# A layer-norm, projection and outer-product kernel: emptying PSUM by ScalarE, a transposed product, and a shorter root

## The chip, the cores and the metric

The kernel runs on one core of one Trainium2 chip. The metric is the device time of one execution in microseconds (us). The core has TensorE (PE, matrix products, results in PSUM), VectorE (DVE), ScalarE (ACT), GpSimd (POOL) and SyncE (SP, which here issues most DMA transfers). Each engine works through its own instructions in order and waits on semaphores that other engines raise.

## The reference

The input x is 512 x 512 tokens of 128 channels in float32. One layer is computed, in two parts:

```python
xn = (x - mean(x)) / sqrt(var(x) + 1e-6)                 # over the 128 channels
a  = sigmoid((xn @ Wa1 + ba1) * (xn @ Wa2 + ba2))         # 16 channels
b  = sigmoid((xn @ Wb1 + bb1) * (xn @ Wb2 + bb2))
g  = sigmoid(xn @ Wg + bg)                                # 128 channels
z  = einsum('ikc,jkc->ijc', a, b)
x  = x + g * ((layernorm(z) * ln2_g + ln2_b) @ Wz + bz)      # z: layer norm over its 16 channels
t  = layernorm(x)
# 64 experts, softmax of the gate logits over all tokens, for each expert; each expert takes its
# 8 best tokens, pools them, runs a two-layer gelu network and adds its weighted output to them
```

## The kernel before

The tokens are worked off in 256 groups of 8 tiles of 128 tokens (GT = 8, half a group HT = 4). There are two passes and a tail. Between the passes all engines meet at a barrier (`first_over`).

**First pass** (`body1` of each engine; a loop of NCHUNK = 16 chunks of U1 = 16 groups, which all engines but TensorE run as a hardware loop, the first two chunks written out; TensorE's is written out whole). For group n:

- SP (L399 to L418) loads x into one of 8 buffers, when TensorE has transposed the group that was there; it stores the gates of group n-10, and now and then a piece of a transposed (`at_out`).
- VectorE (L827 to L917) takes the statistics of the 8 tiles (`bn_stats`, L855). Once per pair of groups it works off a chain of 16 operations of 16 columns (`norm_op`, L803): the variance (`spread_op`), an inverse square root from a bit trick and two polynomial steps (`root_op`, nine operations), and scale and shift. The chain of pair b starts in the even iteration 2b+2, its operations placed one by one between the statistics, and ends with operations 13, 14 and 15 in the odd iteration 2b+3 (L867, L874, L879), where `norm_ready` is raised (L825). Most operations wait for the one before by a semaphore, `chain1`. VectorE also normalizes the last tile of each group (L904) and makes the products described below.
- POOL (L509 to L522) waits for `norm_ready` and normalizes the other 7 tiles of each group in place (x times scale plus shift, L518).
- TensorE (L1290 to L1327) transposes the tiles of group n (L1306), and between them projects those of group n-1 (L1309) with `w_all`, 64 columns for a and b and 128 for the gate, into PSUM, half a group in two banks. Before it writes a half it waits until the product of that half of the group before has been made (`prod_ready`, L1303).
- ScalarE (L640 to L669) takes, per half, the sigmoid of the gate columns (L652), copies the first 32 projected columns out of PSUM (`p1`, L655), and copies the transposed tiles out (L660). Then it takes the sigmoid of the finished products of group n-2 (L668), reading them with a step of 32 words.
- VectorE's `product` (L842) multiplies the second 32 columns, still in PSUM, by `p1`, per half group: half 1 of group n-7 at the head of an iteration, half 0 of group n-6 in its middle. This is what frees the PSUM banks.

The order on VectorE is written out by hand:

```python
                    product(n - 7, u - 7, 1)                     # L859
                            chain(0, 1)                          # L865, even iterations
                    product(n - 6, u - 6, 0)                     # L886, after four statistics
                        chain(12)                                # L909, even: last
```

**Second pass** (`body2`, 256 groups): z is made column by column on TensorE and centred on VectorE (`take_z`), POOL adds up sums and squares, `zfin_op` (L935) finishes the statistics of a slab of 256 columns with 13 operations that include `root_op`; then per group TensorE makes `make_h` (with `w_z`), VectorE gates it (L999), POOL adds x (L584, L586), VectorE takes the statistics (L1029) and, per pair of groups, a chain of 13 operations (`root2_op`, L962; CH2 = 13). Operations 10, 11 and 12 of it stand at the end of the iteration, one behind the other (L1081 to L1083).

**Tail**: the experts on the chosen tokens. Line numbers below are those of this kernel.

## Time and profile before

| | |
|---|---|
| three runs, median (range) | 3085.29 us (3081.78 to 3092.1) |
| profiled execution, its own time | 3084.8 us |
| its span, first to last instruction | 3083.1 us |
| first pass, from the trace | to about 1195 us |
| second pass | about 1260 to 2950 us |
| VectorE busy | 2589.4 us (84%) |
| TensorE busy | 2505.4 us (81%) |
| POOL busy | 1748.8 us (57%) |
| ScalarE busy | 1354.6 us (44%) |
| DMA, mean | 248 GB/s |

Busy times are sums over instructions of the time in which an engine executed. Instructions of one engine overlap a little: the next one starts before the last has written its result. So what an instruction costs on a full engine is the time from its start to the start of the next, which is less than its own duration. A wait's releaser is inferred from semaphores and can be wrong.

### The profile page before, as it was taken

Reading aid. Unit: us, or ns where it says so; the run is one execution under the profiler, and the core shown is the slowest. Engines: PE = TensorE matmul, PEld = TensorE weight load, DVE = VectorE, ACT = ScalarE, POOL = GpSimd, SP = SyncE. Lnnn points to the kernel's source line nnn. Section 1 sums busy time; section 2 is a strip of 40 time slices with the busy share of each in tenths; the row PEclk is TensorE's granted clock in tenths of the full one; section 3 lists DMA queues with packets and bytes.
Section 4 is the critical chain, followed back from the end, with each engine's and each line's share of the span. In section 5 each row is a group of like instructions: output and inputs, shape, how many; then the busy total and the mean of one; then the engine's idle time right before and its main releaser. Section 6 shows DMA issues by size and latency. Waiting matters only on the chain. (4 is left out here: it accounts for less than half of the span.)

```text
span 3083.1 us, 75376 instructions
## 1 busy us (share of the span) xinstructions
PE 2505.4 (81%) x16595; PEld 2079.9 (67%) x16595; DVE 2589.4 (84%) x10539; ACT 1354.6 (44%) x3008; POOL 1748.8 (57%) x2714
## 2 busy tenths in 40 slices
PE   5888888888888886788988888888888888877726
PEld 4777777777777775576776767667767666756514
DVE  6888888888888882699999998898999999998951
ACT  3766666666666663233333333333333333333310
POOL 4766666666666663565555555555555555544420
PEclk9999999999999998899999999999999989898957
DMA  4888888878887774687887877777777767788806
GB/s 157 256 253 247 254 248 247 253 248 251 247 250 251 250 243 148 204 280 257 272 279 255 278 270 247 242 255 260 267 257 270 264 237 269 258 289 319 319 31 222
DMA packets 276120, 763.25 MB, mean 248 GB/s; under 512 B 45563, under 2 KB 78781, under 8 KB 275645
## 3 DMA queue, kind: packets, MB, share of 16 engines
q1 hardware_dynamic: 246844, 739.94, 72.3%
q10 hardware_dynamic: 28416, 19.09, 2.1%
q8 instruction: 104, 1.70, 0.2%
q14 instruction: 244, 1.99, 0.2%
q0 software_dynamic: 512, 0.53, 0.1%
HBM read 471.74 MB, written 287.70 MB: 246 GB/s over the span
## 5 line engine op out<-in xcount | busy, mean ns | idle before, releaser
L518 POOL TENSOR_SCALAR arena<-arena 128x128 f32<-128x128 f32 x1792 | 776.3, 449 | 391.5 <-DVE arena L825 391.5
L1309 PE MATMUL psum<-w_all,arena 128*128 128x192 f32 x4096 | 913.4, 328 | 0.1
L1306 PE MATMUL psum<-ident,arena 128*128 128x128 f32 x2048 | 566.9, 277 | 180.5 <-DVE arena L849 159.9
L584 POOL TENSOR_TENSOR arena<-arena 128x512 f32<-128x512 f32 x256 | 324.3, 1267 | 679.0 <-DVE arena L999 450.3
L1309 PEld LDWEIGHTS psum<-w_all,arena 128*128 128x128 f32 x4096 | 627.8, 194 | 36.2 <-ACT arena L660 0.4
L711 ACT ACTIVATE arena<-psum 128x1024 f32<-128x1024 f32 x256 | 261.9, 1023 | 885.6 <-PE psum L1379 876.5
L855 DVE BATCH_NORM_STATS2 arena<-arena 128x6 f32<-128x128 f32 x2048 | 532.8, 282 | 1.7
L1029 DVE BATCH_NORM_STATS2 arena<-arena 128x6 f32<-128x128 f32 x2048 | 505.2, 282 | 11.2 <-POOL arena L586 8.9
L1379 PE MATMUL psum<-w_exp,arena 128*128 128x64 f32 x4096 | 510.0, 280 | 0.0
L1379 PEld LDWEIGHTS psum<-w_exp,arena 128*128 128x128 f32 x4096 | 504.9, 201 | 0.0
L652 ACT ACTIVATE arena<-psum 128x512 f32<-128x512 f32 x512 | 305.8, 597 | 357.5 <-PE psum L1309 351.9
L1306 PEld LDWEIGHTS psum<-ident,arena 128*128 128x128 f32 x2048 | 288.1, 141 | 253.8 <-issue 181.0
L1351 PE MATMUL psum<-w_z,arena 64*128 64x512 f32 x1024 | 307.0, 678 | 64.4 <-DVE arena L999 62.8
L999 DVE TENSOR_TENSOR arena<-psum,arena 128x512 f32<-128x512 f32 x512 | 328.0, 683 | 30.5 <-issue 17.1
L586 POOL TENSOR_TENSOR arena<-arena 128x512 f32<-128x512 f32 x256 | 324.0, 1266 | 0.0
L660 ACT ACTIVATE arena<-psum 128x512 f32<-128x512 f32 x512 | 310.2, 606 | 23.7 <-PE psum L1306 23.7
L1408 PE MATMUL psum<-ident,arena 128*128 128x128 f32 x1024 | 171.7, 294 | 155.1 <-ACT psum L720 155.0
L1372 PE MATMUL psum<-ident,arena 128*128 128x128 f32 x2048 | 293.7, 291 | 1.2 <-POOL arena L586 1.2
L1338 PEld LDWEIGHTS psum<-b_flat,arena 128*128 128x128 f32 x1024 | 193.2, 199 | 149.8 <-issue 116.6
L1408 PEld LDWEIGHTS psum<-ident,arena 128*128 128x128 f32 x1024 | 125.6, 150 | 248.8 <-issue 238.3
L1338 PE MATMUL psum<-b_flat,arena 128*128 (+1 forms) x1024 | 266.6, 406 | 31.8 <-DMA arena<-aT_dram 26.0
L1372 PEld LDWEIGHTS psum<-ident,arena 128*128 128x128 f32 x2048 | 256.1, 152 | 4.8 <-POOL arena L586 2.3
(187 smaller groups left out, 3123.2 us busy)
## 6 DMA issues: line engine op xcount, KB each, us to landing
arena<-in_x_dram SPq DMA_DIRECT2D x512, 512.0 KB, 4.5
gate_dram<-arena SPq DMA_DIRECT2D x256, 512.0 KB, 4.8
arena<-gate_dram SPq DMA_DIRECT2D x256, 512.0 KB, 5.8
out_dram<-arena SPq DMA_DIRECT2D x256, 512.0 KB, 3.1
arena<-aT_dram SPq DMA_DIRECT2D x128, 256.0 KB, 5.2
aT_dram<-arena SPq DMA_DIRECT2D x64, 256.0 KB, 3.1
b_flat<-in_L_ffn_weight_dram ACTq DMA_DIRECT2D x64, 256.0 KB, 5.5
b_flat<-in_L_ffn_weight_dram SPq DMA_DIRECT2D x32, 512.0 KB, 11.3
```

What stands on the lines that cost most here:

```text
L518: norm = G.tensor_scalar(x_in[:, s, t], x_in[:, s, t], norm1[:, par, 0, i + t:i + t + 1], norm1[:, par, 1, i + t:i + t + 1], ALU.mult, ALU ...
L584: G.tensor_tensor(yg[:, s, 0:HT], yg[:, s, 0:HT], xg[:, s, 0:HT], ALU.add)
L586: G.tensor_tensor(yg[:, s, HT:GT], yg[:, s, HT:GT], xg[:, s, HT:GT], ALU.add).then_inc(y_ready, 1)
L660: A.activation(xT1[:, half], psum[:, half, :], ACT.Copy).then_inc(xt_ready, 1)
L855: last = V.bn_stats(st1[:, u // 2 % 2, u % 2 * GT + t], x_in[:, u % NX1, t])
L999: V.tensor_tensor(tiles, psum[:, half, :], tiles, ALU.mult).then_inc(done, 1)
L1029: last = V.bn_stats(st2[:, u // 2 % 2, u % 2 * GT + t], yg[:, u % NX, t])
L1306: xt = PE.transpose(psum[:, half, t * P:(t + 1) * P], x_in[:, u % NX1, half * HT + t], ident[:, :])
L1309: pr = PE.matmul(psum[:, 2 + 2 * half + t // 2, at:at + 4 * C + CZ], xT1[:, half, t * P:(t + 1) * P], w_all[:, :], start=True, stop=True)
L1338: last = PE.matmul(psum[:, bank, 0:SLAB], at_in[:, slot, k], ba_all[:, k, c, z_cols(slab)], start=(k == 0), stop=(k == KB - 1))
L1372: last = PE.transpose(psum[:, 2 + t // HT, t % HT * P:(t % HT + 1) * P], yg[:, v % NX, t], ident[:, :])
L1379: last = PE.matmul(psum[:, 4 + v % 2, t * E:(t + 1) * E], yT[:, t * P:(t + 1) * P], w_exp[:, :], start=True, stop=True)
```

## The change

The change has these parts.

1. ScalarE copies all 64 projected columns of a half out of PSUM, into a new buffer `proj` (two groups deep). TensorE's wait before it overwrites a bank is for this copy (`p1_ready`).
2. VectorE makes one product per group, of group n-7, in the middle of the iteration, from `proj` alone (SBUF). It writes it transposed, so that ScalarE's last sigmoid reads in order. There is one buffer for the product instead of two. ScalarE waits for the whole product.
3. A tile is normalized as (x - mean) times scale; the chain makes the mean with one operation and needs no shift. The "+1" of the shift moves into ScalarE's copy of the transposed tiles (`bias=1.0`).
4. The root is a bit trick and a quartic in two quadratic factors: eight operations for nine, in all three places where it is used. The first pass's chain is 13 operations (CH1 counts all but the last), all in the even iteration; CH2 and CH3 become 12.
5. To make room, `w_z` is made in a setup buffer, parked in DRAM by ScalarE, and loaded again by SP at the head of the second pass; TensorE waits for it before its first use.

```diff
-SEED_GAIN = 0.703952253
...
+ROOT_A = (-2.0 * 1.68908173, 1.68908173 ** 2 + 0.69757253 ** 2)
+ROOT_B = (-2.0 * 0.35966216, 0.35966216 ** 2 + 0.97660152 ** 2)
...
-CH1 = 15
-CH2 = 13
-CH3 = 13
+CH1 = 12
+CH2 = 12
+CH3 = 12
...
-        p1 = carve(2, HT, 2 * C)
-        prod = carve(2, GT, 2 * C)
+        proj = carve(2, GT, 4 * C)
+        prod = carve(2 * C, GT)
...
+            sp.dma_start(w_z, w_z_dram).then_inc(w_z_back, 16)
             for n in range(3):
                 if n < 2:
                     sp.dma_start(yg[:, n], gate_dram[n]).then_inc(g_loaded[n], 16)
...
-                                               norm1[:, par, 1, i + t:i + t + 1], ALU.mult, ALU.add)
+                        norm = G.tensor_scalar(x_in[:, s, t], x_in[:, s, t], norm1[:, par, 1, i + t:i + t + 1],
+                                               norm1[:, par, 0, i + t:i + t + 1], ALU.subtract, ALU.mult)
...
+            act.wait_ge(weights_ready, 1)
+            act.dma_start(w_z_dram, w_z_made).then_inc(w_z_parked, 16)
...
-                            since(act, prod_ready, 2 * (m - 1) + half + 1)
-                            A.activation(p1[:, half].rearrange("p (b t) c -> p b t c", b=2),
-                                         banks[:, :, :, 0:2 * C], ACT.Copy).then_inc(p1_ready, 1)
+                            if half == 0:
+                                since(act, prod_ready, m - 1)
+                            A.activation(proj[:, v % 2, half * HT:(half + 1) * HT].rearrange("p (b t) c -> p b t c", b=2),
+                                         banks[:, :, :, 0:4 * C], ACT.Copy).then_inc(p1_ready, 1)
...
-                            A.activation(xT1[:, half], psum[:, half, :], ACT.Copy).then_inc(xt_ready, 1)
+                            A.activation(xT1[:, half], psum[:, half, :], ACT.Copy, bias=1.0).then_inc(xt_ready, 1)
...
-                        act.wait_ge(prod_ready, 2 * m + 2)
+                        act.wait_ge(prod_ready, m + 1)
...
-                                     prod[:, v % 2].rearrange("p t (w c) -> p w c t", w=2), ACT.Sigmoid).then_inc(ab_ready, 1)
+                                     prod.rearrange("p (w c) t -> p w c t", w=2), ACT.Sigmoid).then_inc(ab_ready, 1)
...
                 if i == 3:
-                    return V.scalar_tensor_tensor(t, t, -1.0, v, ALU.mult, ALU.mult)
+                    return V.tensor_tensor(t, t, v, ALU.mult)
                 if i == 4:
-                    return V.scalar_tensor_tensor(y, t, SEED_STEP, y, ALU.add, ALU.mult)
+                    return V.scalar_tensor_tensor(q, t, ROOT_A[0], t, ALU.add, ALU.mult)
                 if i == 5:
-                    return V.tensor_tensor(t, y, y, ALU.mult)
+                    return V.scalar_tensor_tensor(t, t, ROOT_B[0], t, ALU.add, ALU.mult)
                 if i == 6:
-                    return V.scalar_tensor_tensor(t, t, SEED_GAIN ** 2, v, ALU.mult, ALU.mult)
-                if i == 7:
-                    return V.scalar_tensor_tensor(t, t, -10.0 / 3.0, t, ALU.add, ALU.mult)
-                return V.scalar_tensor_tensor(y, t, 5.0, y, ALU.add, ALU.mult)
+                    return V.scalar_tensor_tensor(y, q, ROOT_A[1], y, ALU.add, ALU.mult)
+                return V.scalar_tensor_tensor(y, t, ROOT_B[1], y, ALU.add, ALU.mult)
...
-                    def product(m, v, half):
+                    def product(m, v):
                         if valid(m):
-                            dve.wait_ge(p1_ready, 2 * m + half + 1)
-                            since(dve, ab_ready, m - 1)
+                            dve.wait_ge(p1_ready, 2 * m + 2)
+                            since(dve, ab_ready, m)
                             dve.sem_inc(dve_gate, 1)
...
+                            V.tensor_tensor(prod.rearrange("p w t -> p t w"), proj[:, v % 2, :, 2 * C:4 * C],
+                                            proj[:, v % 2, :, 0:2 * C], ALU.mult).then_inc(prod_ready, 1)
...
-                    product(n - 7, u - 7, 1)
-                    if chains:
-                        if even:
-                            dve.wait_ge(bn_done, 2 * b + 2)
-                            since(dve, xn_high, 2 * b - 2)
-                            dve.sem_inc(dve_gate, 1)
-                            chain(0, 1)
-                        else:
-                            chain(13)
+                    if chains and even:
+                        dve.wait_ge(bn_done, 2 * b + 2)
+                        since(dve, xn_high, 2 * b - 2)
+                        since(dve, xn_own, 2 * b - 2)
+                        dve.sem_inc(dve_gate, 1)
+                        chain(0, 1)
...
-                    product(n - 6, u - 6, 0)
+                    product(n - 7, u - 7)
...
                     chain(10)
                     chain(11)
-                    chain(12)
...
-                            since(pe, prod_ready, 2 * (m - 1) + half + 1)
+                            since(pe, p1_ready, 2 * (m - 1) + half + 1)
...
+            pe.wait_ge(w_z_back, 16)
             make_h(0)
```

## Rows read from the trace of the kernel before

**Rows 1.** Stretches: length, busy us (x count) of PE, PEld, DVE, ACT, POOL; PEclk, DMA, GB/s.

```profile
700.00:900.00 200.00, 169.19 (x1113) 149.84 (x1112) 170.25 (x855) 135.22 (x312) 134.16 (x311) 1.00 0.81 249
1400.00:1600.00 200.00, 175.22 (x1148) 140.86 (x1146) 190.46 (x672) 67.44 (x144) 113.48 (x106) 0.95 0.78 267
```

**Rows 2.** Waits from 400 to 1000 us: us in total, times, longest.

```profile
PE psum L1306 <- DVE arena L849: 86.9, 134, 1.7
DVE arena L849 <- ACT arena L655: 61.9, 67, 2.9
```

**Rows 3.** Groups of instructions from 400 to 1000 us, VectorE.

```profile
L855 DVE BATCH_NORM_STATS2 arena<-arena 128x6 f32<-128x128 f32 x1071 | 279.3, 282 | 1.0
...
L849 DVE TENSOR_TENSOR arena<-psum,arena 128x128 f32<-128x128 f32 x267 | 76.4, 286 | 64.4 <-ACT arena L655 61.9
...
L799 DVE SCALAR_TENSOR_TENSOR arena<-arena 128x16 f32<-128x16 f32 x67 | 18.3, 273 | 12.8 <-DVE arena L809 4.1
```

**Rows 4.** Timeline of the first pass: start us, us, engine line.

```profile
797.87 0.27 ACT L655 ACTIVATE arena<-psum 128x128 f32<-128x128 f32 x1
...
799.95 0.27 ACT L655 ACTIVATE arena<-psum 128x128 f32<-128x128 f32 x1
...
800.31 0.29 DVE L849 TENSOR_TENSOR arena<-psum,arena 128x128 f32<-128x128 f32 x1 [2.69 <-ACT arena L655]
...
806.09 0.29 DVE L855 BATCH_NORM_STATS2 arena<-arena 128x6 f32<-128x128 f32 x1
...
806.32 0.17 DVE L821 SCALAR_TENSOR_TENSOR arena<-arena 128x16 f32<-128x16 f32 x1
...
806.41 0.28 DVE L855 BATCH_NORM_STATS2 arena<-arena 128x6 f32<-128x128 f32 x1
...
807.12 0.27 DVE L849 TENSOR_TENSOR arena<-psum,arena 128x128 f32<-128x128 f32 x1
...
807.31 0.86 DVE L855 BATCH_NORM_STATS2 arena<-arena 128x6 f32<-128x128 f32 x4
...
808.70 0.27 ACT L655 ACTIVATE arena<-psum 128x128 f32<-128x128 f32 x1
...
809.15 0.29 DVE L849 TENSOR_TENSOR arena<-psum,arena 128x128 f32<-128x128 f32 x1 [0.73 <-ACT arena L655]
...
809.48 0.19 DVE L795 TENSOR_TENSOR arena<-arena 128x16 f32<-128x16 f32 x1
```

**Rows 5.** Lines one by one: min/median/max ns, first and last start.

```profile
L951 DVE TENSOR_TENSOR arena<-arena x8: 424/424/427, 1249.7 to 2693.9; 128x256 f32<-128x256 f32 x8
...
L1259 DVE COPY b_flat<-psum x2: 380/382/384, 3030.1 to 3030.3; 128x128 f32<-128x128 f32 x2
...
L1263 DVE COPY arena<-psum x1: 292/292/292, 3066.4 to 3066.4; 128x128 f32<-128x128 f32 x1
...
L668 ACT ACTIVATE b_flat<-arena x256: 631/666/682, 51.1 to 1180.4; 128x256 f32 x112, 128x256 f32<-128x256 f32 x16
...
L686 ACT ACTIVATE arena<-b_flat x120: 402/416/420, 1211.8 to 2687.1; 128x256 f32 x72, 128x256 f32<-128x256 f32 x48
```

**Rows 6.** Timeline at the change of passes, SP's queue.

```profile
1195.11 0.43 SPq L434 DMA_DIRECT2D arena<-in_x_dram  x1
```

**Rows 7.** Timeline of the second pass, the end of a chain.

```profile
1506.91 0.17 DVE L787 SCALAR_TENSOR_TENSOR arena<-arena 128x16 f32<-128x16 f32 x1
...
1507.24 0.18 DVE L789 SCALAR_TENSOR_TENSOR arena<-arena 128x16 f32<-128x16 f32 x1
...
1507.56 0.17 DVE L790 SCALAR_TENSOR_TENSOR arena<-arena 128x16 f32<-128x16 f32 x1
...
1507.81 1.29 DVE L999 TENSOR_TENSOR arena<-psum,arena 128x512 f32<-128x512 f32 x2
```

**Rows 8.** Groups of instructions from 1300 to 2900 us, VectorE.

```profile
L999 DVE TENSOR_TENSOR arena<-psum,arena 128x512 f32<-128x512 f32 x488 | 312.7, 683 | 27.1 <-issue 17.1 <-PE psum L1351 3.8
```

**Rows 9.** L795 from 1300 to 2900 us: min/median/max ns.

```profile
L795 DVE TENSOR_TENSOR arena<-arena x123: 167/404/1156, 1300.2 to 2897.2; 128x16 f32<-128x16 f32 x123
```

More of the change, by code:

```diff
@@ L25 @@
 SEED = 0x5F1FFFF9
-SEED_GAIN = 0.703952253
-SEED_STEP = 2.38924456
-STEP_GAIN = 0.375 * SEED_GAIN
-ROOT_UNIT = 1.0 / (ROOT_CZ * STEP_GAIN) ** 2
-UNIT = 1.0 / STEP_GAIN ** 2
+ROOT_GAIN = 0.76283453
+ROOT_A = (-2.0 * 1.68908173, 1.68908173 ** 2 + 0.69757253 ** 2)
+ROOT_B = (-2.0 * 0.35966216, 0.35966216 ** 2 + 0.97660152 ** 2)
+ROOT_UNIT = 1.0 / (ROOT_CZ * ROOT_GAIN) ** 2
+UNIT = 1.0 / ROOT_GAIN ** 2
 GT = 8
@@ L79, in build @@
     gate_dram = nc.dram_tensor("gate_dram", (NG, P, GT, CZ), F32, kind="Internal").ap()
+    w_z_dram = nc.dram_tensor("w_z_dram", (P, HT, CZ), F32, kind="Internal").ap()
     cand_dram = nc.dram_tensor("cand_dram", (P, NCH, K + 1), F32, kind="Internal").ap()
@@ L97, in build @@
         w_exp = sb("w_exp", [P, E])
-        w_z = sb("w_z", [P, HT, CZ])
         gate_b_col = sb("gate_b_col", [P, 1])
-        ARENA = 14928
+        ARENA = 15424
         arena = sb("arena", [P, ARENA])
@@ L159, in build @@
         tmp2 = carve(4, 2 * GT)
+        w_z = carve(HT, CZ)
         yroot = carve(2, 2 * GT)
@@ L227, in build @@
         weights_ready = sem("weights_ready")
+        w_z_parked = sem("w_z_parked")
+        w_z_back = sem("w_z_back")
         pool_gate = sem("pool_gate")
@@ L648, in body1 @@
                             act.wait_ge(proj_ready, 2 * m + half + 1)
+                            if isinstance(m, int) and m == 0 and half == 0:
+                                act.wait_ge(w_z_parked, 16)
                             if half == 0:
@@ L768, in _, with root_op @@
             for j in range(HT):
-                V.tensor_scalar(w_z[:, j, :], wz_fold, z_mask[:, j:j + 1], None, ALU.mult)
+                V.tensor_scalar(w_z_made[:, j, :], wz_fold, z_mask[:, j:j + 1], None, ALU.mult)
             V.drain().then_inc(weights_ready, 1)
-            def root_op(i, v, y, t):
+            def root_op(i, v, y, t, q):
                 if i == 0:
@@ L798, in spread_op @@
                 if i == 2:
-                    return V.scalar_tensor_tensor(tmp[:, 0], tmp[:, 0], ROOT_UNIT * CZ / 4.0, tmp[:, 0], ALU.mult, ALU.mult)
-                return V.scalar_tensor_tensor(tmp[:, 1], tmp[:, 1], ROOT_UNIT, tmp[:, 0], ALU.mult, ALU.add)
-            def norm_op(i, r, u, par, base):
-                st, y, shift = st1[:, par], norm1[:, par, 0], norm1[:, par, 1]
-                if i < 2:
-                    spread_op(i, st, tmp1, EPS_C).then_inc(chain1, 1)
-                elif i == 2:
-                    V.tensor_tensor(tmp1[:, 2], st[:, :, 1], st[:, :, 4], ALU.add).then_inc(chain1, 1)
-                elif i < 5:
+                    return V.scalar_tensor_tensor(tmp[:, square], tmp[:, 0], ROOT_UNIT * CZ / 4.0, tmp[:, 0], ALU.mult, ALU.mult)
@@ L811, in norm_op @@
+                return V.scalar_tensor_tensor(tmp[:, 1], tmp[:, 1], ROOT_UNIT, tmp[:, square], ALU.mult, ALU.add)
+            def norm_op(i, par, base):
+                st, y, mean = st1[:, par], norm1[:, par, 0], norm1[:, par, 1]
+                if i > 1:
                     dve.wait_ge(chain1, base + i)
                     dve.sem_inc(dve_gate, 1)
-                    spread_op(i - 1, st, tmp1, EPS_C).then_inc(chain1, 1)
-                elif i < 14:
-                    dve.wait_ge(chain1, base + i)
-                    dve.sem_inc(dve_gate, 1)
-                    root_op(i - 5, tmp1[:, 1], y, tmp1[:, 3]).then_inc(chain1, 1)
-                elif i == 14:
-                    dve.wait_ge(chain1, base + i)
-                    dve.sem_inc(dve_gate, 1)
-                    V.scalar_tensor_tensor(tmp1[:, 2], tmp1[:, 2], -0.5, y, ALU.mult, ALU.mult).then_inc(chain1, 1)
-                else:
-                    dve.wait_ge(chain1, base + i)
-                    dve.sem_inc(dve_gate, 1)
-                    V.tensor_scalar(shift, tmp1[:, 2], 1.0, None, ALU.add).then_inc(norm_ready, 1)
+                if i < 3:
+                    spread_op(i, st, tmp1, EPS_C, 2).then_inc(chain1, 1)
+                elif i == 3:
+                    V.scalar_tensor_tensor(mean, tmp1[:, 0], 0.5, st[:, :, 4], ALU.mult, ALU.add).then_inc(chain1, 1)
+                elif i == 4:
+                    spread_op(3, st, tmp1, EPS_C, 2).then_inc(chain1, 1)
+                else:
+                    root_op(i - 5, tmp1[:, 1], y, tmp1[:, 3], tmp1[:, 2]).then_inc(chain1 if i < 12 else norm_ready, 1)
@@ L872, in body1 @@
                         chain(2, 3)
-                    else:
-                        chain(14)
                     stats(1)
@@ L877, in body1 @@
                         chain(4)
-                    else:
-                        chain(15)
                     stats(2)
@@ L1351, in make_h @@
                     last = PE.matmul(psum[:, half, :], znT[rows, u // ZB % 2, u % ZB],
-                                     w_z[rows, :, :].rearrange("p t c -> p (t c)"), start=True, stop=True)
+                                     w_z[rows].rearrange("p t c -> p (t c)"), start=True, stop=True)
                 last.then_inc(h_psum, 1)
```

24 lines of the change are left out of this document (8 added, 16 removed).

## The prediction

> **What bounds the kernel now.** I read the stretches first. The first pass (to about 1195 us) and the second (from about 1260) look alike: in both VectorE has the largest busy share, 170.25 of 200 us in one and 190.46 of 200 in the other [rows 1]; the others have slack (TensorE 169.19 and 175.22 is the nearest), and the DMA share is 0.81 and 0.78. In the first pass 15% of VectorE is idle, so I went on to the waits: VectorE waits 61.9 us in 600 for ScalarE's copy at L655, 67 times, and TensorE waits 86.9 us for VectorE's product L849 [rows 2]. The two feed each other: the product reads PSUM and so frees the bank, TensorE may then project the next half group into it, ScalarE then makes the copy, and the next product needs that. The groups of lines give the period: 1071 statistics in 600 us at 16 to a pair of groups are 66.9 pairs, 8.96 us each [rows 3]; 256 groups make 128 pairs, of which 127 are counted as steady.
>
> Not all of the wait is that loop. The product at 800.31 follows 2.69 us of idleness that the view puts down to the copy at 799.95; counted through, its own half was copied at 797.87. It stands where VectorE's loop of 16 groups turns over, once in eight pairs, and the change leaves that turn. The common case is the product at 809.15: 0.73 us idle, its copy ran from 808.70 to 808.97 [rows 4]. So of 61.9/67 = 0.92 us per pair, 2.69/8 = 0.34 is the turn and **0.58 us is the loop through PSUM**. All else in VectorE's 8.96 us is its own issue, so what leaves VectorE there shortens the period.
>
> **The first pass, per pair.**
> (a) The wait, -0.58. ScalarE now empties the bank (both projections in one copy), and TensorE waits for that copy. The product of group g runs in VectorE's iteration g+7, two to three iterations after the copy. Next late is ScalarE: its last copy-out (L668) now waits for a product made later, with the next group's sigmoid and copies queued behind it and TensorE behind those. It is busy for 135.22 of 200 us [rows 1], so I cost this at nothing; the rival below has its price.
> (b) Four products leave. They are 286 ns each [rows 3], but they overlap their neighbours: from start to start 0.19 us (807.12 to 807.31), and 0.33 where the semaphore check stands too (809.15 to 809.48) [rows 4]. 3 x 0.20 + 0.33 = -0.93.
> (c) Three small operations leave (one of the root, the shift's two). An operation and a statistic together take 0.32 us (806.09 to 806.41), a statistic alone 0.20 (807.12 on, four in 0.86 with the tail of the last) [rows 4]: about 0.12 each, and less where it fills a gap. I take -0.30.
> (d) One more wait at the head of the chain, and POOL running beside one more of the chain's operations: while POOL normalizes, a small operation takes 0.27 us (L799 [rows 3]) against 0.17 (L821 [rows 4]). +0.10.
> (e) Two products of a whole group enter, and their price is in no row. Without any penalty: 128 more columns cost 424 - 286 = 138 ns (L951 [rows 5] against L849), so 0.19 + 0.14 = 0.33 us each, the lower end. But the result is written transposed, each element eight words after the last. The nearest VectorE row is L1259, 382 ns for 128 scattered elements where L1263 takes 292 for 128 in a row: +0.09, so +0.18 for 256. Another engine shows more: ScalarE's L668 reads 256 elements with a step and takes 666 ns, L686 416 without, +0.25 [rows 5]. I take +0.22, since L1259 is the same engine but has wider steps. Both inputs are now in SBUF, and POOL is running; I add 0.06, from nothing up to the 0.10 of (d). So 0.61 each, +1.22. Upper end: twice ScalarE's penalty and 0.10, 0.93 each.
> The Trainium skill (Vector Engine (DVE) Microarchitecture Reference, 5.2 Measured stream behaviour on trn2) speaks against the change: a destination that moves by 24 words each element runs at 2.50 ns per column instead of 1.05, while a hop of 4 KiB costs 1.71. By the first, my estimate is a product of 0.33 + 0.37 + 0.06 = 0.76 us and a kernel of 3022 us; by the second 0.56. L1259 here is at the second.
> Sum: -0.58 - 0.93 - 0.30 + 0.10 + 1.22 = -0.49 us, x 127 = **-62 us**. Period 8.47: TensorE (169.19/200 x 8.96 = 7.6 us per pair) and the DMA engines (0.81 x 8.96/8.47 = 0.86) stay under it.
>
> Moved at no cost: the tiles as (x - mean) times scale are one operation as before; the +1 sits in ScalarE's PSUM copy; L655's copy doubles but ScalarE has room; norm_ready now comes at the end of the even iteration, so POOL starts earlier, which also brings the first tile forward (-1 us at the start). ScalarE's parking of w_z waits for the setup, with nothing due on ScalarE before the first tile is transposed. Its reload is one DMA more on SP's queue ahead of the second pass's first loads: about 0.43 us of issue [rows 6], on the path, +0.5; TensorE needs it only for the first gate product, behind the 19 first columns of z.
>
> **The second pass.** The same chain runs once per two groups on an engine that is busy 95% of the time. After the last statistic its steps stand alone, each waiting for the one before: 1506.91, 1507.24, 1507.56, then L999 at 1507.81 [rows 7]. One step fewer is 0.32 us, 128 times, -41. VectorE's largest waits there are small (L999: 27.1 us in 1600 [rows 8]), but a faster VectorE meets them oftener: I take 85%, **-35 us**. The column statistics lose one 128x256 operation in eight slabs, 0.42 each (L951 [rows 5]), -3.
>
> Sum: -62 - 35 - 3 - 1 + 0.5 = about -100 on the profiled execution's 3084.8 us, which is the median (3085.3) within 0.5. Because the -35 is cautious and not more, I say 2983.
>
> **Rivals.**
> A, the transposed write is free: 0.33 a product, -1.05 x 127 = -133, second pass in full: 3084.8 - 133 - 41 - 4 = 2907. Against it: L1259 and L668. Chance 0.13.
> B, the write costs double what L668 shows: about 0.85 a product, the first pass gains nothing, 3084.8 - 39 = 3046. For it: L668 shows a penalty of 0.25 on another engine at a step of 32 words; against it: VectorE's own row. Chance 0.15.
> C, the change does not part TensorE from VectorE: ScalarE stands at L668 for the later product, TensorE waits for the copies behind it, and the wait of 0.58 comes back elsewhere: 2983 + 74 = 3057. For it: one product buffer instead of two, so product, L668 and next product follow each other. Against: from a product to the one that depends on it through ScalarE and TensorE lie three groups, some 12 us, with two groups of ScalarE (135.22/200 x 4.48 = 3.0 us each) to do. Chance 0.08.
> D, slower than before: the product, now with two SBUF inputs, is held by POOL's running operation. L795, of that kind, takes 167 ns at best in the second pass, 404 in the middle and 1156 at worst beside POOL's long additions [rows 9]. It decides from 1.01 us a product (127 x (2p - 1.71) = 39). With 0.33 + 0.25 + 0.62 = 1.20: +88 - 39, 3134. Against it: in the first pass POOL's operations are short and L799 loses 0.10. Chance 0.06.
> The Trainium skill (SBUF — State Buffer, Who interferes with whom) has this rule: a VectorE instruction with two SBUF inputs contends with a GpSimd instruction that reads SBUF, and the one that came later blocks fully. L795 agrees.
>
> **How the numbers follow.** Forecast 0.58, A 0.13, B 0.15, C 0.08, D 0.06. The forecast's own range is 2945 to 3020 (product 0.50 to 0.75). The whole range reaches towards A and takes in B: 2920 to 3050. A measurement tells 0.3%, 9 us, from no change. All cases but D are faster by more than that; for stalls that I do not see I give faster 0.86, same 0.06, slower 0.08.
>
> **What would show it.** In the changed trace: VectorE's idleness before the product gone but for the turns, TensorE waiting for ScalarE instead; the product's duration, 0.55 to 0.75 us; L668 nearer to 0.42 us as its input is now contiguous; the pair at about 8.5 us; three serial steps instead of four before L999. I am wrong if the product takes over 0.9 us, if VectorE waits at it for ScalarE, or if the second pass keeps its length although its chain is shorter.

## The result, and the profile after

The changed kernel is **slower**: 3318.24 us median of 4 runs (3313.15 to 3327.59) against 3086.93 us of before, ratio 1.0753 [1.0719, 1.0787] (in brackets the 95% interval). The forecast was 2983, faster. The profiled execution took 3313.15 us, its span 3311.4.

The stretches first, as in [rows 1]. The second pass begins about 1554 us now, so its stretch is a later one. Columns: length, busy us (x count) of PE, PEld, DVE, ACT, POOL; PEclk, DMA, GB/s.

```profile
700.00:900.00 200.00, 145.29 (x901) 120.04 (x900) 132.88 (x602) 110.39 (x252) 200.00 (x252) 1.00 0.65 203
...
1700.00:1900.00 200.00, 175.78 (x1199) 140.88 (x1198) 192.55 (x678) 70.25 (x151) 118.09 (x111) 0.98 0.82 277
```

In the first pass POOL is busy for 200.00 of 200 us, and every other engine has become idler: VectorE 132.88 instead of 170.25. The second pass looks as before. The waits from 400 to 1000 us (us in total, times, longest), as in [rows 2]:

```profile
ACT arena L661 <- PE psum L1295: 242.0, 216, 1.9
...
DVE arena L803 <- POOL arena L523: 185.2, 54, 4.3
PE psum L1292 <- POOL arena L523: 164.9, 215, 1.5
ACT b_flat L678 <- DVE arena L846: 15.7, 27, 0.6
```

VectorE and TensorE wait for POOL's L523, the tile's (x - mean) times scale. VectorE stands at L803, the first operation of a chain, until POOL has read the scales and means that this chain overwrites. The wait at the product, 61.9 us before, is not in the list. The groups of lines of the same stretch (POOL, VectorE, ScalarE; busy us, mean ns) give the price:

```profile
L523 POOL TENSOR_SCALAR arena<-arena 128x128 f32<-128x128 f32 x754 | 601.2, 813 | 0.0
...
L851 DVE BATCH_NORM_STATS2 arena<-arena 128x6 f32<-128x128 f32 x860 | 213.1, 278 | 1.3 <-issue 1.3
L846 DVE TENSOR_TENSOR arena<-arena 128x256 f32<-128x256 f32 x108 | 73.8, 683 | 2.8
L893 DVE TENSOR_SCALAR arena<-arena 128x128 f32<-128x128 f32 x107 | 35.7, 334 | 0.0
...
L678 ACT ACTIVATE b_flat<-arena 128x256 f32 x107 | 45.2, 423 | 27.3 <-DVE arena L846 15.7 <-issue 11.6
```

The same view of the kernel before has this for POOL, and for VectorE's tile:

```profile
L518 POOL TENSOR_SCALAR arena<-arena 128x128 f32<-128x128 f32 x938 | 406.0, 448 | 195.0 <-DVE arena L825 195.0
...
L904 DVE TENSOR_SCALAR arena<-arena 128x128 f32<-128x128 f32 x133 | 44.7, 336 | 0.0
```

One tile on POOL went from 448 to 813 ns, with the same shape and the same two operands; only the operations changed, from multiply and add to subtract and multiply. VectorE runs the identical form at L893 in 334 ns, against 336 for its multiply and add at L904 before. The timeline (start us, us) shows what a pair of groups looks like:

```profile
799.86 12.67 POOL L523 TENSOR_SCALAR arena<-arena 128x128 f32<-128x128 f32 x16
...
804.63 0.32 DVE L893 TENSOR_SCALAR arena<-arena 128x128 f32<-128x128 f32 x1
807.97 0.38 DVE L803 TENSOR_TENSOR arena<-arena 128x16 f32<-128x16 f32 x1 [3.01 <-POOL arena L523]
```

16 tiles in 12.67 us are 0.79 us each, with no gap: POOL's 14 tiles of a pair need 14 x 0.79 = 11.1 us, and the measured period is 11.16 (mean over pairs 20 to 100, from the starts of the statistics), against 8.99 before. The last product ends at 1473.9 us instead of 1180.2, +294. The second pass (start of VectorE's first gating of the second pass, L988, to the end of the last) takes 1601.6 us instead of 1663.2, -62. Together +232 of the span's +228.

### The profile page after: what moved, and what is told of

It reads as the page before. It is cut to its first block and busy times, and to the rows that moved or that the text cites. A ratio compares the mean times of both kernels' runs of the same rounds, so it can differ in the third digit from the quotient of the medians.

```text
span 3311.4 us, 73409 instructions
## 1 busy us (share of the span) xinstructions
PE 2528.9 (76%) x16595; PEld 2041.4 (62%) x16595; DVE 2517.7 (76%) x9763; ACT 1360.0 (41%) x3008; POOL 2406.6 (73%) x2714
## 5 line engine op out<-in xcount | busy, mean ns | idle before, releaser
L523 POOL TENSOR_SCALAR arena<-arena 128x128 f32<-128x128 f32 x1792 | 1433.9, 816 | 30.3 <-DVE arena L798 30.3
L1295 PE MATMUL psum<-w_all,arena 128*128 128x192 f32 x4096 | 923.7, 328 | 0.1
L1295 PEld LDWEIGHTS psum<-w_all,arena 128*128 128x128 f32 x4096 | 648.7, 198 | 34.8 <-ACT arena L670 0.4
L1292 PEld LDWEIGHTS psum<-ident,arena 128*128 128x128 f32 x2048 | 287.3, 140 | 555.8 <-POOL arena L523 541.9
L1018 DVE BATCH_NORM_STATS2 arena<-arena 128x6 f32<-128x128 f32 x2048 | 504.8, 282 | 22.6 <-POOL arena L591 18.1
L851 DVE BATCH_NORM_STATS2 arena<-arena 128x6 f32<-128x128 f32 x2048 | 507.1, 278 | 3.4 <-issue 3.3
L1366 PE MATMUL psum<-w_exp,arena 128*128 128x64 f32 x4096 | 495.2, 275 | 0.0
L1366 PEld LDWEIGHTS psum<-w_exp,arena 128*128 128x128 f32 x4096 | 489.2, 196 | 0.0
L803 DVE TENSOR_TENSOR arena<-arena 128x16 f32<-128x16 f32 x256 | 122.7, 479 | 442.0 <-POOL arena L523 441.8
L988 DVE TENSOR_TENSOR arena<-psum,arena 128x512 f32<-128x512 f32 x512 | 327.8, 682 | 32.9 <-issue 23.1
L1337 PE MATMUL psum<-arena 64*128 64x512 f32 x1024 | 299.7, 663 | 50.5 <-DVE arena L988 48.7
L1395 PEld LDWEIGHTS psum<-ident,arena 128*128 128x128 f32 x1024 | 124.3, 149 | 236.8 <-issue 226.4
## 6 DMA issues: line engine op xcount, KB each, us to landing
b_flat<-in_L_ffn_weight_dram SPq DMA_DIRECT2D x32, 512.0 KB, 11.1
```

The source lines that it names most:

```text
L523: norm = G.tensor_scalar(x_in[:, s, t], x_in[:, s, t], norm1[:, par, 1, i + t:i + t + 1], norm1[:, par, 0, i + t:i + t + 1], ALU.subtract, ...
L851: last = V.bn_stats(st1[:, u // 2 % 2, u % 2 * GT + t], x_in[:, u % NX1, t])
L988: V.tensor_tensor(tiles, psum[:, half, :], tiles, ALU.mult).then_inc(done, 1)
L1018: last = V.bn_stats(st2[:, u // 2 % 2, u % 2 * GT + t], yg[:, u % NX, t])
L1292: xt = PE.transpose(psum[:, half, t * P:(t + 1) * P], x_in[:, u % NX1, half * HT + t], ident[:, :])
L1295: pr = PE.matmul(psum[:, 2 + 2 * half + t // 2, at:at + 4 * C + CZ], xT1[:, half, t * P:(t + 1) * P], w_all[:, :], start=True, stop=True)
```

## Experiments

Each kernel is the changed one with the edit shown, or the kernel before where that is said. "The pair" is the first pass's period, measured as above. The kernel before was measured again beside each set of experiments, with medians of 3078 to 3098 us; each ratio is to the one beside it, so times of different experiments compare only to some 10 us.

**1. The same value without a subtraction.** The chain makes -mean, and POOL and VectorE add it.

```diff
-                    V.scalar_tensor_tensor(mean, tmp1[:, 0], 0.5, st[:, :, 4], ALU.mult, ALU.add).then_inc(chain1, 1)
+                    V.scalar_tensor_tensor(mean, tmp1[:, 0], -0.5, st[:, :, 4], ALU.mult, ALU.subtract).then_inc(chain1, 1)
...
-                                               norm1[:, par, 0, i + t:i + t + 1], ALU.subtract, ALU.mult)
+                                               norm1[:, par, 0, i + t:i + t + 1], ALU.add, ALU.mult)
...
-                                        ALU.subtract, ALU.mult).then_inc(xn_own, 1)
+                                        ALU.add, ALU.mult).then_inc(xn_own, 1)
```

> The changed kernel, but the chain makes the negative mean and POOL and VectorE normalize a tile as (x + (-mean)) times scale: add then multiply in place of subtract then multiply, nothing else. Theory 1a (POOL's subtract is what costs 0.81 us instead of 0.43): POOL's operation falls to about 0.43 us, the first pass to about 8.4 us per pair, the kernel to 2960 to 2990 us. Theory 1b (any form but multiply then add is slow on POOL): 0.81 us stays, 3318 us. Theory 2 (POOL is held up by VectorE's product, now with two SBUF inputs, and by what else shares SBUF with it): 0.81 us stays, 3318 us.

Measured: 2895.77 us (2893.85 to 2897.71), ratio to before 0.9383 [0.9368, 0.9399]. Stretch, waits and groups of this kernel, in that order:

```profile
700.00:900.00 200.00, 189.17 (x1251) 171.31 (x1250) 185.73 (x837) 149.74 (x350) 166.35 (x350) 0.98 0.88 280
```

```profile
POOL arena L523 <- DVE arena L798: 96.7, 76, 3.6
ACT b_flat L678 <- DVE arena L846: 92.4, 72, 3.4
...
DVE arena L803 <- issue: 10.4, 5, 2.5
...
DVE arena L803 <- POOL arena L523: 4.5, 4, 1.2
```

```profile
L523 POOL TENSOR_SCALAR arena<-arena 128x128 f32<-128x128 f32 x1057 | 503.7, 491 | 96.7 <-DVE arena L798 96.7
...
L846 DVE TENSOR_TENSOR arena<-arena 128x256 f32<-128x256 f32 x151 | 94.7, 627 | 1.6
```

One word (and a sign) is worth 422 us of 3318. POOL waits again, the pair falls to 7.98 us, and TensorE (189 of 200) and VectorE (186) are the busiest. Theory 1a holds, 1b and 2 fall. Its sizes missed: POOL's tile is 491 ns for 0.43 us, the pair 7.98 for 8.4, the time below its 2960 to 2990.

**2. Which form is dear.** POOL's first four tiles of a group use four forms, the other three multiply and add (`one` and `two` are the two columns of `norm1`).

```diff
+                        if t == 0:
+                            norm = G.tensor_scalar(x_in[:, s, t], x_in[:, s, t], one, two, ALU.subtract, ALU.mult)
+                        elif t == 1:
+                            norm = G.tensor_scalar(x_in[:, s, t], x_in[:, s, t], one, two, ALU.add, ALU.mult)
+                        elif t == 2:
+                            norm = G.tensor_scalar(x_in[:, s, t], x_in[:, s, t], two, one, ALU.mult, ALU.add)
+                        elif t == 3:
+                            norm = G.tensor_scalar(x_in[:, s, t], x_in[:, s, t], two, one, ALU.mult, ALU.subtract)
+                        else:
+                            norm = G.tensor_scalar(x_in[:, s, t], x_in[:, s, t], two, one, ALU.mult, ALU.add)
```

> The changed kernel with POOL's seven tiles of a group normalized in different forms, one line each: tile 0 subtract then multiply, tile 1 add then multiply, tile 2 and 4 to 6 multiply then add, tile 3 multiply then subtract, all with the same two columns as operands; only tile 0 and VectorE's tile hold the normalized values, so the outputs are others. Theory 1a: tiles 0 and 3 take 0.81 us, the rest 0.43. Theory 1b: tiles 0, 1 and 3 take 0.81. Theory 2: all lines take the same time, whatever the form.

Measured once: 2940.08 us. The groups of lines from 400 to 1000 us, POOL, L525 for t = 0 down to L533 for the rest:

```profile
L533 POOL TENSOR_SCALAR arena<-arena 128x128 f32<-128x128 f32 x440 | 223.5, 517 | 0.0
L531 POOL TENSOR_SCALAR arena<-arena 128x128 f32<-128x128 f32 x147 | 126.4, 860 | 0.0
L525 POOL TENSOR_SCALAR arena<-arena 128x128 f32<-128x128 f32 x146 | 120.2, 823 | 0.0
L527 POOL TENSOR_SCALAR arena<-arena 128x128 f32<-128x128 f32 x146 | 71.3, 488 | 0.0
L529 POOL TENSOR_SCALAR arena<-arena 128x128 f32<-128x128 f32 x147 | 69.1, 470 | 0.0
```

Side by side in one kernel, the two forms with a subtraction take 823 and 860 ns, the three without 470 to 517. It doesn't matter whether the subtraction comes first or second. That is theory 1a's pattern. POOL has no gap here.

**3. The kernel before, with the subtraction alone.**

```diff
-                        norm = G.tensor_scalar(x_in[:, s, t], x_in[:, s, t], norm1[:, par, 0, i + t:i + t + 1],
-                                               norm1[:, par, 1, i + t:i + t + 1], ALU.mult, ALU.add)
+                        norm = G.tensor_scalar(x_in[:, s, t], x_in[:, s, t], norm1[:, par, 1, i + t:i + t + 1],
+                                               norm1[:, par, 0, i + t:i + t + 1], ALU.subtract, ALU.mult)
```

> The kernel before, with one thing changed: POOL's operation is subtract then multiply with the two columns exchanged, so that its tiles hold (x - shift) times scale and the outputs are others. Theories 1a and 1b: POOL takes 0.81 us an operation, 14 x 0.81 = 11.4 us a pair against 8.96, and the kernel takes 3330 to 3400 us. Theory 2: POOL stays at 0.45 us and the kernel at 3087 us.

Measured once: 3342.74 us, the pair 10.97, as theories 1a and 1b had it. POOL's line:

```profile
L518 POOL TENSOR_SCALAR arena<-arena 128x128 f32<-128x128 f32 x767 | 601.1, 798 | 0.0
```

Without the new product, the copy out of PSUM or the new root the tile takes 798 ns. That refutes contention between POOL and the whole-group product as the cause.

**4. The changed kernel with scale and shift.** One operation more at the end of the chain (shift = -mean times scale; `tmp1[:, 4]` holds -mean), tiles by multiply and add.

```diff
-CH1 = 12
+CH1 = 13
...
-                                               norm1[:, par, 0, i + t:i + t + 1], ALU.subtract, ALU.mult)
+                                               norm1[:, par, 1, i + t:i + t + 1], ALU.mult, ALU.add)
...
+                    V.tensor_tensor(mean, tmp1[:, 4], y, ALU.mult).then_inc(norm_ready, 1)
...
```

> The changed kernel with the normalization as scale and shift again (multiply then add on POOL and VectorE); the chain has one operation more, at its end, which makes the shift. Theories 1a and 1b: POOL at 0.43 to 0.45 us, first pass about 8.6 to 8.8 us per pair, kernel 2980 to 3010 us. Theory 2: POOL stays at 0.81 us, 3318 us.

Measured: 2941.44 us (2928.04 to 2948.18), ratio 0.9519 [0.9495, 0.9543], POOL's tile 493 ns, the pair 8.26. This is a second way out of the subtraction, and better than its forecast (8.6 to 8.8 us, 2980 to 3010). The pair is 0.28 us longer than in experiment 1, not the 0.10 that step (c) put on one operation. The extra operation stands after the last statistic of its iteration, where each step waits for the one before, as in [rows 7] (0.32).

**5. What the transposed write costs.** Experiment 1 with the product written in order.

```diff
-        prod = carve(2 * C, GT)
+        prod = carve(GT, 2 * C)
...
-                            V.tensor_tensor(prod.rearrange("p w t -> p t w"), proj[:, v % 2, :, 2 * C:4 * C],
+                            V.tensor_tensor(prod, proj[:, v % 2, :, 2 * C:4 * C],
...
-                                     prod.rearrange("p (w c) t -> p w c t", w=2), ACT.Sigmoid).then_inc(ab_ready, 1)
+                                     prod.rearrange("p t (w c) -> p w c t", w=2), ACT.Sigmoid).then_inc(ab_ready, 1)
```

> neg_mean_add (2896 us) with the product written in the order in which it is read, not transposed; ScalarE's last sigmoid then reads with a step of 32 words again (0.67 us instead of 0.42). Theory (the scattered write costs, VectorE bounds the first pass): the product's duration falls from 0.63 to about 0.43 to 0.45 us, its step on VectorE from 0.46 to about 0.33, two per pair and 127 pairs: 33 us less, 2863 us. Rival 1 (the scattered write is free; the length comes from the 256 elements and POOL beside it): duration and time stay, 2896 us. Rival 2 (it costs, but TensorE, at 189 of 200 us, already sets the pace): the duration falls and the time stays within 10 us of 2896.

Measured: 2882.54 us (2878.66 to 2890.47), ratio 0.9344 [0.9307, 0.9381]; the lowest median of this study. Its stretch and groups:

```profile
700.00:900.00 200.00, 189.88 (x1267) 172.46 (x1266) 184.72 (x850) 163.77 (x356) 168.02 (x357) 0.99 0.90 284
```

```profile
L846 DVE TENSOR_TENSOR arena<-arena 128x256 f32<-128x256 f32 x154 | 64.2, 417 | 1.1
...
L678 ACT ACTIVATE b_flat<-arena 128x256 f32 x153 | 101.1, 661 | 66.8 <-DVE arena L846 63.4 <-issue 3.1
```

The product takes 417 ns instead of 627, and from its start to the next instruction's start 0.34 us instead of 0.46 (means over 100 to 1000 us). ScalarE's read pays the 0.24 us instead (661 for 419), on an engine with room. The pair falls by 0.13 us (7.98 to 7.85), not by the twice 0.12 that leave VectorE: in time 13 us, between the theory's 33 and rival 2's "within 10". TensorE is busy for 190 of 200 us and DMA at 0.90; that these held the rest back is argued, not shown.

**6. The old root in experiment 1.**

```diff
-CH1 = 12
+CH1 = 13
...
                 if i == 3:
-                    return V.tensor_tensor(t, t, v, ALU.mult)
+                    return V.scalar_tensor_tensor(t, t, -1.0, v, ALU.mult, ALU.mult)
...
```

> neg_mean_add with the root of nine operations of the kernel before in both chains and the column statistics. Theory (the shorter chain is what the second pass gained): the second pass goes back from 12.80 to about 13.2 us per pair, +50 us, the first pass loses 0.15 to 0.30 us per pair, +20 to +38 us: 2965 to 2985 us. Rival (the second pass gained from something else in the change): it stays at 12.8, and the kernel comes to 2916 to 2934 us.

Measured: 2972.66 us (2966.56 to 2979.85), ratio 0.9636 [0.9597, 0.9675]. The theory holds. One step less in the root is worth 2972.7 - 2895.8 = 77 us between these two kernels. Of the 71.6 us between the two spans, 37.7 lie before the last product (the pair takes 0.26 us more) and 32.7 in the second pass (1644.6 for 1611.9).

**7. The copy out of PSUM and the single product alone.** The old root (as in 6) and scale and shift (as in 4): 15 operations, the last three behind the even iteration's last statistic.

```diff
...
-                        chain(12)
+                        chain(12, 13, 14)
```

> neg_mean_add with the root of nine operations and with scale and shift (multiply then add) as in the kernel before: of the change there remain ScalarE's copy of both projections, TensorE's wait for that copy, the one transposed product per group and w_z's detour. Theory (the parting of TensorE from VectorE is worth 0.6 to 0.75 us a pair and the two products cost what the four did): 8.3 to 8.5 us per pair in the first pass against 8.99, and the second pass as before: 3015 to 3035 us. Rival (the wait comes back elsewhere, as at ScalarE's last copy): 8.9 us per pair or more, 3075 us or more.

Measured once: 3073.79 us, the pair 8.96: almost nothing gained, the rival's number.

**8. The same, with its last two operations in the odd iteration,** as the kernel before has them.

```diff
+                    elif chains:
+                        chain(13)
...
                     stats(0)
...
+                    else:
+                        chain(14)
...
-                        chain(12, 13, 14)
+                        chain(12)
```

> psum_copy_alone (8.96 us per pair in the first pass), but the last two operations of its chain stand among the statistics of the odd iteration, as the kernel before has them, and not one behind the other at the end of the even one. Theory (emptying PSUM by ScalarE frees the 0.6 to 0.75 us of waiting, and psum_copy_alone gave them back in three serial steps of 0.2 to 0.35 us): 8.2 to 8.4 us per pair, kernel 2990 to 3015 us. Rival (the copy alone brings nothing, the gain of neg_mean_add comes from the shorter chain): 8.8 to 9.0 us per pair, 3060 to 3090 us.

Measured: 3070.28 us (3064.84 to 3076.43), ratio 0.9922 [0.9902, 0.9942]; the pair 8.94. Moving the serial steps gained almost nothing, the rival's number again. Its timeline shows another reason (start us, us, in brackets idle before and releaser):

```profile
502.05 0.49 PE L1306 MATMUL psum<-w_all,arena 128*128 128x192 f32 x2
...
505.09 0.17 DVE L785 TENSOR_SCALAR arena<-arena 128x16 int32<-128x16 int32 x1 [3.65 <-issue]
...
506.86 0.42 ACT L678 ACTIVATE b_flat<-arena 128x256 f32 x1 [6.86 <-DVE arena L850]
...
508.62 0.45 PE L1303 MATMUL psum<-ident,arena 128*128 128x128 f32 x1 [6.08 <-ACT arena L670]
...
508.86 0.85 PE L1306 MATMUL psum<-w_all,arena 128*128 128x192 f32 x2
```

VectorE stands for 3.65 us with nothing to wait for ("issue"), just ahead of the product. ScalarE waits 6.86 us for that product at L678, TensorE then 6.08 us for ScalarE's copies. After its pause TensorE runs at the lower of its two levels, 1.2 GHz: the granted clock is 0.50 there, 1.00 before, and a pair of projections takes 0.85 us instead of 0.49.

```profile
494.00:502.00 8.00, 7.24 (x50) 6.54 (x49) 4.99 (x23) 4.38 (x11) 6.37 (x14) 1.00 0.86 284
508.00:514.00 6.00, 5.38 (x20) 4.87 (x21) 5.72 (x25) 3.55 (x9) 4.58 (x10) 0.50 0.59 155
```

Such stalls come up to twice per turn of VectorE's loop of 16 groups, at the same one or two instructions of a kernel each time. Idle stretches of VectorE over 1 us between 100 and 1000 us, with the instructions before and after, counted from its starts and ends (before's are the turns of [rows 4]). The stalls ahead of L785 have no wait at all. At a turn (L803, L805, and L849 in before) the first part is a wait for a semaphore; after the last semaphore that counts, 0.6 to 2.4 us remain in which VectorE waits for nothing.

```
                       times   us together   between
before                    11          30.9   L904 and L849
neg_mean_add              13          20.1   L893 and L803
scale_and_shift            3           3.2   L895 and L803
root_of_nine               3           3.3   L895 and L805
psum_copy_alone         5+11     7.4 + 31.0   L897 and L805, L855 and L785
psum_copy_old_order    11+11    25.6 + 35.0   L901 and L805, L855 and L785
```

Experiment 8 has 60.6 us of them where experiment 7 has 38.4. The 22 us are 0.22 us per pair and can hide what moving the two steps gained, so the serial steps are not cleared.

**9 and 10. Instructions that do nothing.** Experiment 1 with waits on a semaphore that has long been raised, in every iteration (9, the diff) or in the even ones (10, `range(3 if even else 0)`).

```diff
+                    for _ in range(3):
+                        dve.wait_ge(weights_ready, 1)
                     stats(0)
```

> The kernel neg_mean_add with three more semaphore waits per group at the head of VectorE's statistics, on a semaphore that was raised in the setup, so that they are always met: 48 instructions more per turn of VectorE's loop of 16 groups, 571 as in psum_copy_alone instead of 523, and nothing else. Theory: the stalls of VectorE that wait for nothing depend on how many instructions the loop holds or where they lie, not on what they do: between 100 and 1000 us the stalls over 1 us change from 13 with 20 us together to about 11 with 30 us or more, each near 3 us, and ScalarE and TensorE stand behind them as in psum_copy_alone; the waits themselves are hidden behind the statistics or take up to 0.04 us each, 0 to 0.24 us per pair; time 2910 to 2960. Rival: the stalls belong to what the instructions of psum_copy_alone do (its later chain); then the padding leaves 13 stalls of 1.5 us at the same place and the time is 2896 plus the waits alone, 2896 to 2925.

> The kernel neg_mean_add with the same three waits in even iterations only: 24 instructions more per turn, 547 as in scale_and_shift and root_of_nine. Theory (the number of instructions per turn sets the stalls): between 100 and 1000 us about 3 stalls over 1 us with some 3 us together, as in those two, instead of 13 with 20 us; the time is 2896 minus up to 20 us plus the cost of three waits per pair (0 to 0.12 us, 0 to 15 us): 2876 to 2911. Rival: the padding does not touch the stalls, 13 with 20 us stay, 2896 to 2911 and no fewer stalls.

Measured: 2949.70 us (2945.41 to 2954.84), ratio 0.9577 [0.9542, 0.9611], with the waits everywhere; 2892.43 (2889.06 to 2898.57), ratio 0.9390 [0.9359, 0.9421], with them in even iterations. The stalls are 12 of 38.4 us and 12 of 18.9 in the first, a single one of 1.0 us in the second (13 of 20.1 without padding). The trace shows 555 and 539 instructions of VectorE per turn, fewer than the 571 and 547 expected. From the waits of the first:

```profile
ACT b_flat L678 <- DVE arena L846: 127.5, 79, 6.9
...
PE psum L1294 <- ACT arena L670: 57.7, 41, 6.1
...
DVE arena L851 <- issue: 29.8, 14, 4.2
```

Instructions without any work move, make and remove the stalls, as the theories had it; the rivals, by which the stalls stay, fall. With them in every iteration there are 37 us more of stalls and the time is 54 us longer: the pair goes from 7.98 to 8.56. Of these 0.58 us, 0.37 are stalls (57.3 us in 105 pairs against 20.1 in 113); the rest is put on the six waits of a pair, which is an estimate. Removing the stalls gained nothing that shows: experiment 10 has 0.9390 where experiment 1 has 0.9383, and less the stalls its pair is longer (7.91 for 7.80). That the number per turn alone sets them falls, though: 547 (scale_and_shift) has three short ones, 555 has 24.

**11 and 12. The copy alone, padded.** Experiment 7 with the same waits, in even iterations (11, the diff) or in all (12).

```diff
+                    for _ in range(3 if even else 0):
+                        dve.wait_ge(weights_ready, 1)
                     stats(0)
```

> The kernel psum_copy_alone (old root, scale and shift, ScalarE's copy of both projections, one product per group) with three always-met semaphore waits in VectorE's even iterations. In padded_by_24 such waits, which do nothing, took the stalls over 1 us between 100 and 1000 us from 13 to 1, in padded_by_48 they made 24 of them. Theory: psum_copy_alone gained nothing because of its 16 stalls of 38 us together and what stands behind them (TensorE and its clock); if this padding moves them away (fewer than 5 stalls, under 6 us), the pair comes to 8.5 us or less and the time to 2990 to 3030; if it leaves them or makes more (20 us or over), the time stays within 3050 to 3100. Rival: the emptying of PSUM by ScalarE is worth nothing by itself with the old chain; then the pair stays at 8.85 us or more and the time at 3055 or more although the stalls are gone.

> The same with the three waits in every iteration. The same two theories: by the first, time goes with the stalls (under 5 of them between 100 and 1000 us: 2990 to 3035; 20 us of them or more: 3055 to 3110); by the rival the pair stays at 8.85 us or more whatever the stalls do. If both paddings keep the stalls, what the copy alone is worth stays open.

Measured: 3012.03 us (3007.20 to 3013.69), ratio 0.9749 [0.9732, 0.9765], one stall of 1.0 us, the pair 8.58; and 3038.49 (3032.93 to 3048.31), ratio 0.9832 [0.9815, 0.9848], 12 stalls of 22.7 us, the pair 8.81. The first in its stretch and its waits:

```profile
700.00:900.00 200.00, 176.51 (x1168) 158.12 (x1167) 183.01 (x832) 137.92 (x329) 155.09 (x325) 1.00 0.82 262
```

```profile
ACT b_flat L678 <- DVE arena L850: 187.7, 139, 2.3
...
PE psum L1301 <- ACT arena L670: 66.8, 107, 1.5
```

Time goes with the stalls: 38.4, 22.7 and 1.0 us of them give pairs of 8.96, 8.81 and 8.58, though the instructions that work are the same. Per pair the stalls are 0.38, 0.22 and 0.01 us; less them, all three kernels are at 8.58. The rival falls as it was put (8.85 or more although the stalls are gone). The theory's sizes were somewhat off: 8.58 for "8.5 or less", and 3038 where 20 us of stalls were to give 3055 or more.

What the copy alone is worth stays open even so. The kernel before has 30.9 us of stalls itself, 0.31 per pair, and was not padded. Less them its pair of 8.99 is 8.68, so by this estimate only about 0.10 of the 0.41 us that experiment 11 gained would be the copy's, with the end of its chain standing alone behind the statistics; the rest would be stalls that the padding took away.

## Why the prediction was wrong, point by point

**The step that failed** is the one costed at nothing: "the tiles as (x - mean) times scale are one operation as before". It is one operation still, but on POOL it takes 0.81 us instead of 0.45, and POOL then needs 14 x 0.79 = 11.1 us per pair where VectorE needs about 8. Experiments 1 to 3 show it from three sides: without the subtraction the kernel takes 2896 us, and the kernel before takes 3343 with it. No row of before held a subtraction on POOL, so by the prediction's own manner its cost was unknown and had to be bounded. The bound from which it decides was in reach: POOL had 8.96 us for 14 tiles, so anything above 0.64 us a tile makes POOL the bound.

The other steps can be read from experiment 1, which differs in that word and a sign. Its 2896 us lie below the whole range of 2920 to 3050: without the failed step the forecast would have missed the other way. The prediction had -0.49 us per pair; measured is 7.976 - 8.989 = -1.01. By VectorE's starts and idle times from 100 to 1000 us, per pair:

- **(a) the wait at the product, -0.58:** 91.2 us in 100.4 pairs before (0.91), of which 30.9 (0.31) are the turn. In experiment 1 there are 2.4 us in 113.5 pairs at the product (0.02) and 20.4 at L803, the turn (0.18): -0.71. The loop through PSUM went as forecast, 0.60 to 0.02; the turn's stall, which the change was to leave, became shorter by 0.13 as well, and nothing forecast that.
- **(b) and (e), four products for two, +0.29:** 4 x 0.236 = 0.94 before, 2 x 0.462 = 0.92 after: nothing. The mis-sized term is (e): 0.46 us a product for 0.61. In order it is 0.34 (experiment 5), next to the lower end of 0.33, so the transposed write costs 0.12 of issue and not 0.22, and POOL beside it added nothing that shows there. The duration, 0.55 to 0.75 us, was right (627 ns), but the next instruction starts before that ends.
- **(c) and (d), -0.20:** the rest, -0.28. Right in sign; an operation at the end of the chain is worth 0.26 to 0.28 (experiments 4 and 6 against 1), more than 0.10. Experiments 4 and 6 have 17 us less of stalls than experiment 1; against experiment 10 (7.92 us), which has next to none, the differences are 0.34 and 0.32.
- **L678** fell to 419 ns (0.42 was forecast), and the reload of `w_z` took 0.34 us of SP's queue at 1488.14 (0.5 was forecast).

**The second pass, -35:** -62 in the changed kernel, -51 in experiment 1. The end of a chain, in the changed kernel's timeline, answers to [rows 7]. Behind the last statistic stand three steps instead of four:

```profile
1701.22 0.17 DVE L795 SCALAR_TENSOR_TENSOR arena<-arena 128x16 f32<-128x16 f32 x1
1701.54 0.17 DVE L797 SCALAR_TENSOR_TENSOR arena<-arena 128x16 f32<-128x16 f32 x1
1701.86 0.17 DVE L798 SCALAR_TENSOR_TENSOR arena<-arena 128x16 f32<-128x16 f32 x1
1702.04 1.29 DVE L988 TENSOR_TENSOR arena<-psum,arena 128x512 f32<-128x512 f32 x2
```

The mechanism was right: in experiment 6 the step put back gives 32.7 us of the second pass back. The size can't be read closely from one pair of kernels. Over the seven kernels with the short root the pass took 1601.6 to 1620.7 us, over the seven with the root of nine 1642.3 to 1674.9; the means differ by 46.5, above the 41 that the full step gives. Within either group, which runs the same operations there, it varies by 19 to 33 us.

**The rivals.** D gave slower, at 3134, but by another mechanism: the product held by POOL. With POOL busy all the time the product took 603 ns at least and 810 at most (median 644), and 0.52 us from start to start on average, far from the 1.01 from which D decides. C's place is real: ScalarE waits at L678 for the product (92.4 us in 600 in experiment 1, 187.7 in experiment 11), and through it a stall of VectorE reaches TensorE. Its price, the 0.58 come back, did not: the pair of experiment 1 is 1.01 shorter. A's number, 2907, is the nearest to experiment 1, but by luck: its reason, a transposed write that is free, doesn't hold (0.12 us a product), and other terms were larger than forecast.

By the estimate from the Trainium skill (Vector Engine (DVE) Microarchitecture Reference, 5.2 Measured stream behaviour on trn2) the transposed product would take 0.76 us, or 0.56 by its cheaper figure; the measured 0.46 between starts is below both, so the measurement decides, and it favours the small penalty. The Trainium skill (SBUF — State Buffer, Who interferes with whom) has a VectorE instruction with two SBUF inputs contend with a GpSimd instruction that reads SBUF, for ports that one of them locks; the product's 603 to 810 ns beside POOL's 813 ns tiles, which left no gap, don't show a block as long as a tile for this pair of instructions.

**What stays open.** What inside the chip makes a subtraction on POOL slow wasn't tried. Nor is it shown why VectorE stalls in its loop: padding that does no work moves and removes the stalls, so they hang on which instructions the loop holds, but no run tells whether their number, their place or the time they take decides. The kernel before with padding, which would tell what the copy alone is worth, and experiment 5 with padding that removes its stalls weren't tried.

## What to carry to other kernels

An operation that keeps its shape and its count but changes its arithmetic is a new operation: bound its cost on the engine that runs it, by that engine's spare time per tile, before calling it free. On POOL prefer a form without a subtraction; here a negated mean, made once for 16 tiles, removed it for nothing. And when a change to a looped program gains nothing, look first for idle time that waits for nothing, and move it by a few inert instructions, in both kernels, before judging the change.

## What the runs showed of the hardware

- POOL's two-operation pass over 128x128 float32 takes 0.45 to 0.52 us with multiply and add in any order, and 0.80 to 0.86 with a subtraction in either place (the kernel before and after, experiments 1 to 3). VectorE shows no such difference: 334 ns at L893 with the subtraction, beside a POOL that never pauses, and 336 at L904 before with multiply and add.
- VectorE's loop has stalls of 1.0 to 4.2 us; 0.6 to 4.2 us of each wait for nothing. They come at most twice per turn, and inert instructions make or remove them (experiments 9 to 12). In experiments 7, 11 and 12 the pair grows by just their length; in experiment 10 their removal gained nothing that shows.
- After a pause of 6.08 us TensorE ran at a granted clock of 0.50 for at least the next 5 us (508 to 514 us of experiment 8). That this makes a stall of VectorE dearer than its own length is not shown: by experiments 7, 11 and 12 it costs just that.
